# Attention output in groups of four heads instead of two, and the output products one slot later

**Profiler page.** How to read it: one execution, slowest core, us unless ns; L and a number is a source line. 1 busy time by engine, 2 the same in 40 slices (tenths; PEclk the granted TensorE clock), 3 DMA queues, 4 the chain that set the end, 5 groups by cost and what they waited for, 6 DMA issues and landing times.

```text
span 1115.8 us, 26098 instructions
## 1 busy us (share of the span) xinstructions
PE 1074.8 (96%) x9392; PEld 882.7 (79%) x9392; DVE 708.6 (64%) x1798; ACT 810.1 (73%) x2561; POOL 507.0 (45%) x553
## 2 busy tenths in 40 slices
PE   5999999999999899999999999999999999999998
PEld 4777888888688788788888888788877888787786
DVE  7767766666666466756667566765667666655543
ACT  6777867876776586877778677786778767767656
POOL 2344544444544354544545445543545435444533
PEclk9999999999999999999999999999999999999999
DMA  9201000000000000000000000000000000000000
GB/s 262 85 1 43 1 2 5 2 2 6 5 1 7 8 1 5 1 7 7 1 5 2 7 8 1 5 1 13 2 4 3 7 1 1 1 2 1 7 1 13
DMA packets 13557, 15.15 MB, mean 14 GB/s; under 512 B 3252, under 2 KB 11192, under 8 KB 13432
## 3 DMA queue, kind: packets, MB, share of 16 engines
q1 hardware_dynamic: 12776, 11.19, 3.7%
q10 hardware_dynamic: 656, 2.31, 0.7%
HBM read 12.18 MB, written 1.31 MB: 12 GB/s over the span
## 4 chain that ended last, share of the span: by engine, by line
PE 77%; ACT 11%; DVE 7%; issue 5%; DMA 0%; SPq 0%; ACTq 0%; DVEq 0%
PE o_bank L1117 14%; PE s_bank L1062 13%; PE t_bank L1078 12%; PE pa L1014 10%; PE y_bank L1135 6%; ACT prob L560 6%; PE pb L1014 6%; PE pa L1022 3%; ACT pT L575 3%; DVE nmax L737 3%; PE pb L1203 2%; PE pb L1022 2%; ACT qk_hi L587 1%; PE y_bank L1283 1%; PE pa L1215 1%
## 5 line engine op out<-in xcount | busy, mean ns | idle before, releaser
L474 POOL TENSOR_TENSOR prob<-prob,rinv 128x512 f32<-128x512 f32 (+2 forms) x416 | 424.9, 1042 | 578.8 <-DVE rinv L745 578.8
L560 ACT ACTIVATE prob<-s_bank,nmax 128x256 f32<-128x256 f32 (+2 forms) x832 | 382.9, 472 | 230.6 <-DVE nmax L737 229.9
L737 DVE TENSOR_REDUCE nmax<-s_bank 128x2 f32<-128x512 f32 (+2 forms) x416 | 267.2, 684 | 167.0 <-PE s_bank L1062 166.0
L575 ACT ACTIVATE pT<-t_bank 128x512 f32<-128x512 f32 (+1 forms) x416 | 224.2, 601 | 29.1 <-PE t_bank L1078 28.1
L1078 PE MATMUL t_bank<-ident,prob 128*128 128x128 f32 (+2 forms) x1664 | 214.3, 271 | 0.0
L1078 PEld LDWEIGHTS t_bank<-ident,prob 128*128 128x128 f32 (+2 forms) x1664 | 184.8, 141 | 6.7 <-issue 3.6
L1117 PE MATMUL o_bank<-pT,val_buf 128*64 128x256 f32 x1280 | 173.4, 392 | 7.9 <-ACT pT L575 7.6
L560 ACT ACTIVATION_READ_ACCUMULATOR prob<-s_bank,nmax 128x1 f32 (+1 forms) x832 | 168.7, 203 | 0.0
L806 DVE TENSOR_TENSOR qk_lo<-pa,qk_hi 128x512 fp32r<-128x512 f32 x149 | 102.8, 690 | 47.2 <-ACT qk_hi L587 47.2
L745 DVE RECIPROCAL rinv<-rsum 128x2 f32<-128x2 f32 (+1 forms) x416 | 64.8, 161 | 105.1 <-ACT prob L560 103.1
L1117 PEld LDWEIGHTS o_bank<-pT,val_buf 128*64 128x64 f32 x1280 | 77.6, 136 | 59.3 <-ACT pT L575 16.1
(11 more groups left out here) (233 smaller groups left out, 1855.9 us busy)
## 6 DMA issues: line engine op xcount, KB each, us to landing
wo<-in_w_o SPq DMA_DIRECT2D x2, 800.0 KB, 13.1
xs<-in_x SPq DMA_DIRECT2D x8, 160.0 KB, 2.3
second_buf<-in_w_main ACTq DMA_DIRECT2D x2, 640.0 KB, 4.3
out<-o_sb SPq DMA_DIRECT2D x8, 160.0 KB, 1.9
second_buf<-in_w_ctx SPq DMA_DIRECT2D x1, 960.0 KB, 12.3
second_buf<-in_w_rem ACTq DMA_DIRECT2D x2, 480.0 KB, 5.3
ctx_in<-in_ctx SPq DMA_DIRECT2D x8, 96.0 KB, 2.0
wf<-in_w_f SPq DMA_DIRECT2D x1, 400.0 KB
```

The source lines that it names most:

```text
L474: pool.tensor_tensor(p, p, r, ALU.mult).then_inc(sems["norm_ready"], 1)
L560: last = act.activation(prob[0:min(q, P), i % RING, t * k:t * k + k], s_bank[i % 2][0:min(q, P), t * TOK:t * TOK + k], ACT.Exp, bias=nmax[ ...
L575: act.activation(pT[:, i % RINGT, :, 0:width], src, ACT.Copy).then_inc(sems["pT_ready"], 1)
L737: dve.tensor_reduce(nmax[0:q, i % RINGT, :], s_bank[i % 2][0:q, :].rearrange("p (t k) -> p t k", t=2)[:, :, 0:k], AX.X, ALU.max, negate=Tr ...
```

**Timings so far.**

| | before |
|---|---|
| median of 3 runs (lowest to highest) | 1123.81 us (1119.8 to 1124.71) |
| the profiled execution's own time | 1117.81 us |
| its span | 1115.8 us |
| mean granted TensorE clock | 0.997 |
| TensorE matmul busy | 1074.8 us (96%) |
| ScalarE busy | 810.1 us (73%) |
| VectorE busy | 708.6 us (64%) |
| GpSimd busy | 507.0 us (45%) |
| chain that ended last, share on TensorE | 77% |
| value products L1117 for self and cross | x1280, 173.4 us |
| copies of them to `oT`, L754 | x160, 415 ns each |

**Computes.**

```python
# block 1: DIM 160, 20 heads of 64, context width 96, feed-forward 640
def attn(x, ctx, wq, wk, wv, wo, bo):
    q, k, v = heads(x @ wq), heads(ctx @ wk), heads(ctx @ wv)      # 20 heads of 64
    p = softmax(q @ k.T * 64 ** -0.5)
    return merge(p @ v) @ wo + bo
n = layer_norm(x, g1, be1)
x = attn(n, n, wq1, wk1, wv1, wo1, bo1) + x                        # "self"
x = attn(layer_norm(x, g2, be2), context, wq2, wk2, wv2, wo2, bo2) + x   # "cross"
a, gate = split(layer_norm(x, g3, be3) @ w_ff1 + b_ff1)
x = (a * gelu_tanh(gate)) @ w_ff2 + b_ff2 + x

# block 2: 8 heads of 20; the last 4 context tokens are "ca", the other 252 "enc"
hs = mha(x @ Wq, enc @ Wk, enc @ Wv)                               # "enc"
q1 = (ca.T @ Wq_ca)[indices]                                       # 256 rows picked of 96
hs1 = mha(q1, x, x)                                                # "ca"
hs2 = mha(hs1 @ Wq, ca @ Wk_ca, ca @ Wv_ca)
out = (hs + hs2) @ Wout + b_out + x
```

**Change tried.** Self and cross heads are now grouped by four. Their value products run in every second slot, four heads together, into all 512 columns of `o_bank`; one copy of 512 columns takes them to `oT`. That copy moves on VectorE from just behind the maxima to behind the reciprocals of the slot. The output products of both pairs run at the end of the slot after the value products (for the last group of an attention at the end of the same slot). The second pair's `pT` is waited for only ahead of its own products. `pt` is added in three places of the steady table. In the first three tables the fills of the values (`v0` ...) and `ctx` move, and the last table is re-laid: its first stretch of slots without heads has three instead of five, and it has 40 identity matmuls instead of 64. In a slot with both `rowsN` and `lnNT` the affine step comes after the rows.

```diff
 STEADY = [
-    ("self", 0, ["v0+0 qk4+0 low2-2 pt+0", "qk5+0 ff0-2", "qk6+0 ff1-2", ...
+    ("self", 0, ["v0+0 qk4+0 low2-2 pt+0", "qk5+0 ff0-2 pt+0", "qk6+0 ff1-2 pt+0", ...
-    ("cross", -1, [..., "k2_2-1 ln0T+1 res0+1", ...
+    ("cross", -1, [..., "k2_2-1 ln0T+1 res0+1 pt+0", ...
 LAST = [ ...
-    ("enc", -2, ["k2_1+0 v2_1+0 rows1+0", "ln1T+0 v2_2+0 res1+0", "q2_0+0 y2-1 low1+0 ~0,0,10,0", "cq1T-1 x3T-1"]),
+    ("enc", -2, ["k2_1+0 v2_1+0 rows1+0", "ln1T+0 v2_2+0 res1+0", "y2-1 q2_0+0 low1+0", "cq1T-1 x3T-1"]),
...
-    ("enc", -1, ["cq1T+0 - rows2+0", "ln2T+0 - res2+0 ~10,0,0,0", "ff0+0 ff1+0", "ff2+0 cq2-1 ~0,5,0,0"]),
-    ("none", 0, ["ff3+0 ff4+0 ~0,0,6,0", "s2-1 keyT+0 s2exp-1 ~0,5,0,0", "- - s2norm-1", "p2T-1 y2+0 ~0,0,11,0", "c2T-1 x3T+0"]),
-    ("ca", 0, ["q2T+0 c2w-1 ~4,0,0,0", "v2p+0 blocks+0"]),
-    ("enc", 0, ["final-1 -", "- cq2+0 ~0,0,4,0", "s2+0 - s2exp+0 s2norm+0 outres+0", "- p2T+0 ~6,0,0,0"]),
+    ("enc", -1, ["cq1T+0 ln2T+0 rows2+0 ~0,0,10,0", "ff0+0 ff1+0 res2+0", "ff2+0 cq2-1", "ff3+0 ff4+0 ~0,5,0,0"]),
+    ("none", 0, ["s2-1 keyT+0 s2exp-1", "- y2+0 s2norm-1 ~0,5,0,0", "p2T-1 x3T+0 ~0,0,3,0"]),
+    ("ca", 0, ["q2T+0 c2T-1 ~4,0,0,0", "v2p+0 c2w-1"]),
+    ("enc", 0, ["final-1 blocks+0", "- cq2+0 ~0,0,4,0", "s2+0 - s2exp+0 s2norm+0 outres+0", "- p2T+0 ~6,0,0,0"]),
...
+def projected(i):
+    def is_last(g):
+        return UNITS[GROUPS[g][2][-1]][2] == HEADS - 1
+    late, now = ends_group(i - 3), ends_group(i - 2)
+    both = ([late] if late is not None and not is_last(late) else []) + ([now] if now is not None and is_last(now) else [])
+    return [g for g in both if GROUPS[g][0] in ("self", "cross")]
...
                 if kind in ("self", "cross"):
-                    pair = Y_ORDER.index((kind, b)) * PAIRS + h // 2
-                    wait_pos(dve, "wo_done", pair - 1)
-                    dve.tensor_copy(oT[:, pair % 2, :], o_bank[:, 0:TOK]).then_inc(sems["o_ready"], 1)
+                    wait_pos(dve, "wo_done", Y_ORDER.index((kind, b)) * PAIRS + h // 2)
+                    dve.tensor_copy(oT[:].rearrange("p j t -> p (j t)"), o_bank[:, :]).then_inc(sems["o_ready"], 1)
...
-                pe.wait_ge(sems["pT_ready"], members[-1] + 1)
                 wait_pos(pe, "o_ready", g)
+                if kind in ("ca", "enc"):
+                    pe.wait_ge(sems["pT_ready"], members[-1] + 1)
...
+                for j in range(2):
+                    pe.wait_ge(sems["pT_ready"], members[2 * j + 1] + 1)
+                    for c in range(2):
+                        for i in members[2 * j:2 * j + 2]:
+                            h = UNITS[i][2]
+                            last = pe.matmul(o_bank[DH * (h % 2):DH * (h % 2) + DH, j * TOK:(j + 1) * TOK],
+                                             val[:, c, h * DH:(h + 1) * DH], pT[:, i % RINGT, c, :],
+                                             start=(c == 0), stop=(c == 1), skip_group_check=True)
...
-                for t in range(TT):
-                    last = pe.matmul(y_bank[:, t * DIM:(t + 1) * DIM], oT[:, (n * PAIRS + pair) % 2, t * P:(t + 1) * P],
-                                     wo[:, a * PAIRS + pair, :], start=(pair == 0 and t == 0), stop=(pair == PAIRS - 1),
-                                     skip_group_check=True)
-                last.then_inc(sems["wo_done"], 1)
+                for j in range(2):
+                    for t in range(TT):
+                        last = pe.matmul(y_bank[:, t * DIM:(t + 1) * DIM], oT[:, j, t * P:(t + 1) * P],
+                                         wo[:, a * PAIRS + pair + j, :], start=(pair + j == 0 and t == 0),
+                                         stop=(pair + j == PAIRS - 1), skip_group_check=True)
+                    last.then_inc(sems["wo_done"], 1)
...
-                if ended is not None:
-                    project(ended)
+                for g in projected(i):
+                    project(g)
```

More of the change, by code:

```diff
@@ L65 @@
                  "qk6+0 v2+0 stats0+1 wctx1+0", "qk7+0 v3+0 var0+1 lq2+0", "qk8+0 qk9+0 rows0+1", "v4+0 ln0T+1 res0+1",
-                 "- v0+1 low0+1", "qk0+1 v1+1"]),
+                 "- - low0+1", "qk0+1 v0+1"]),
 ]
 SECOND = [
-    ("self", 0, ["qk1+0 v2+0 wq20-1", "qk2+0 v3+0 sum1-1", "qk3+0 v4+0 var1-1 wq21-1", "qk4+0 - rows1-1 lf1-1", "qk5+0 ln1T-1 res1-1",
+    ("self", 0, ["qk1+0 v1+0 wq20-1", "qk2+0 v2+0 sum1-1", "qk3+0 v3+0 var1-1 wq21-1", "qk4+0 v4+0 rows1-1 lf1-1", "qk5+0 ln1T-1 res1-1",
                  "qk6+0 v2_0-1 low1-1", "qk7+0 qk8+0 wf10-1", "qk9+0 k2_0-1 stats0+1 wsmall-1", "q2_0-1 v2_1-1 var0+1 wf11-1",
@@ L161 @@
         continue
-    size = 2 if slot.kind in ("self", "cross") else 4
     for h in (2 * slot.pair, 2 * slot.pair + 1):
         slot.units.append(len(UNITS))
-        if h % size == 0:
+        if h % 4 == 0:
             GROUPS.append((slot.kind, slot.batch, []))
@@ L170 @@
         GROUP.append(len(GROUPS) - 1)
-    if size == 2 and slot.pair == 0:
+    if slot.kind in ("self", "cross") and slot.pair == 0:
         Y_ORDER.append((slot.kind, slot.batch))
+LNS = ("ln0T", "ln1T", "ln2T")
 QK_NAMES = [f"{kind}{c}" for kind in ("qk", "q2_", "k2_") for c in range(10)]
@@ L943, in _ @@
                     maxima(u)
-                if ends_group(i - 2) is not None:
-                    take_o(ends_group(i - 2))
+                ended = ends_group(i - 2)
+                if ended is not None and GROUPS[ended][0] in ("ca", "enc"):
+                    take_o(ended)
                 if slot.due("wk1") is not None:
@@ L961, in _ @@
                 for _, name, b in slot.fills:
-                    take_early(name, b)
+                    if name not in LNS or slot.due(f"rows{name[2]}") is None:
+                        take_early(name, b)
                 due = [(k, slot.due(f"rows{k}")) for k in range(3) if slot.due(f"rows{k}") is not None]
@@ L968, in _ @@
                     inverse(u)
+                for _, name, b in slot.fills:
+                    if name in LNS and slot.due(f"rows{name[2]}") is not None:
+                        affine(int(name[2]), b)
+                if ended is not None and GROUPS[ended][0] in ("self", "cross"):
+                    take_o(ended)
                 if slot.due("wk1r") is not None:
@@ L1106, in values @@
                     return
[L1107 to L1118, removed]
+                if kind == "enc":
+                    for c in range(2):
+                        kk = min(P, k - c * P)
+                        for i in members:
+                            h = UNITS[i][2]
+                            last = pe.matmul(o_bank[PADH * (h % 4):PADH * (h % 4) + PADH, 0:q],
+                                             v2p[0:kk, c, h * PADH:(h + 1) * PADH], pT[0:kk, i % RINGT, c, 0:q],
+                                             start=(c == 0), stop=(c == 1), skip_group_check=True)
+                    last.then_inc(sems["pv_ready"], 1)
+                    return
+                for j in range(2):
+                    pe.wait_ge(sems["pT_ready"], members[2 * j + 1] + 1)
+                    for c in range(2):
+                        for i in members[2 * j:2 * j + 2]:
+                            h = UNITS[i][2]
+                            last = pe.matmul(o_bank[DH * (h % 2):DH * (h % 2) + DH, j * TOK:(j + 1) * TOK],
+                                             val[:, c, h * DH:(h + 1) * DH], pT[:, i % RINGT, c, :],
+                                             start=(c == 0), stop=(c == 1), skip_group_check=True)
                 last.then_inc(sems["pv_ready"], 1)
@@ L1123, in project @@
                 kind, b, members = GROUPS[g]
-                if kind not in ("self", "cross"):
-                    return
                 pair = UNITS[members[0]][2] // 2
```

**Forecast.** The prediction took TensorE to bound the kernel, with matmuls busy for 96% of the span. Its terms, 7 + 6 - 3 + 4, gave 14 us saved, so 1110 us, likely range 1102 to 1121.

**Outcome.** Run time went down by 0.8%.

The changed kernel takes 1110.97 us (median of 8 runs, 1107.59 to 1114.12). The kernel before takes 1118.22 us with all its 8 runs counted (1114.65 to 1124.71); the three runs known beforehand, median 1123.81 us, were among its slower ones. The ratio is 0.992 (95% interval 0.9897 to 0.9943): 0.8% faster.

What follows compares the result with a forecast made beforehand.

Steps and rivals of the forecast that it cites:

- Step 1: Self and cross value products: blocks fall from 160 to 80, each saving 0.09 us of matmul-form change, 7 us in all.
- Step 2: Ahead of the value products: TensorE waits 11.6 us for pT in 30 places, of which 6 us would be saved.
- Step 3: Slots without value products: exponentials' chain less hidden, so the 4.9 us of waits for them may grow by 3 us.
- Step 4: Last table: 24 identity matmuls dropped, worth 5.7 us but partly standing in waits, counted as 4 us for a shorter tail.
- Step 5: First tables: their changes were counted as nothing in the sum.
- The strongest way to the other side: Some 40 short slots: scores wait 0.5 us for exponentials, clock falls in tail, ending near 1130 us; slower chance 0.09.

**Why the prediction came near, and which steps of it failed.**

The forecast was 1110 us, 14 us under the 1123.81 us of the runs then known; measured were 1110.97 us against 1118.22 us, a gain of 7.3 us. The direction held and the time lies in the range, but the size of the gain was about double, and the baseline, 5.6 us lower with more runs, made the time come out close. Two errors cancelled.

**Main cause.** Most of the gain of 0.8% comes from the re-laid tables; grouping value products by four brings nothing by itself and some 2 to 3 us on top of them. With the grouping alone, on the old tables, the kernel took 1.0009 times the time before (0.999 to 1.0027). With the new tables alone, heads in groups of two, it took 0.9915 (0.9885 to 0.9945), which timing cannot tell from the full change with 0.992 (0.9897 to 0.9943). But the executions with the new tables alone had a higher granted clock of TensorE (mean 0.998 against 0.9955). Taken as span times clock over all executions, the new tables alone gain 5.6 us and the full change 8.4 to 8.9 us, so the tables are about two thirds of it. With only the old last table put back the full change took 0.9959 (0.9942 to 0.9975), so about half of the gain is the last table's. The larger terms of that are the third enc slot of its first enc stretch, 8.06 to 5.79 us, where ten identity matmuls went and `y2` now runs ahead of the late input, and the four enc slots up to and with the slots without heads: two took more fills and grew by 2.9 us together (4.15 to 5.31 and 3.84 to 5.56), one shrank from 5.45 to 3.94, and the stretch with the slots without heads fell from 22.24 to 18.23 us.

**Step 1: 7 us from fewer changes of matmul form, all of it reaching the end. It failed there.** The saving in the stream was even larger than said: 16 value entries take 1.87 us where two blocks of 8 took 2.02, so 0.15 us for each of 80 mergers, 12 us in all. What reached the end was nothing on the old tables and some 2 to 3 us on the new ones. The traces show where the rest is lost. Two successive feed-forward slots of 5.45 us each became 4.98 and 5.77 us, a true gain of 0.15. But the third slot of an attention now has neither value nor output products. In the third cross slot TensorE needs less time than the slot's maxima and exponentials: the slot fell from 4.69 to 3.72 us and stopped, with 0.52 us of waiting ahead of the next scores. Two identity matmuls, 0.46 us, put into each of seven such waits left six of the slots at 3.72 and 4.62 us; the seventh, whose wait was 0.28 us, grew by 0.07 us. What is taken from one slot and put into the next only helps while the shorter slot stays above that floor. In the second ca stretch of the last table both slots took 3.83 us before, at the floor, with their value and output products hidden. Now everything falls into the second one, while the first stays at 3.83 us. TensorE's timeline after, for that slot:

```profile
1036.02 1.11 PE L1078 MATMUL s_bank<-second_buf,cq1T 20*96 20x256 f32 x8 [0.61 <-ACT prob L570]
1037.06 1.95 PE L1139 MATMUL o_bank<-pT,val_buf 128*64 128x256 f32 x16
1038.93 0.88 PE L1094 MATMUL t_bank<-ident,prob 96*128 96x96 f32 x8
1040.66 1.35 PE L1157 MATMUL y_bank<-wo,oT 128*128 128x160 f32 x8 [0.84 <-DVE oT L763]
1041.94 1.12 PE L1078 MATMUL s_bank<-k2T,second_buf 20*128 20x252 f32 x8
```

It takes 5.92 us: the slot ahead still ends in a wait of 0.61 us, and the last group's output products stand behind their copy to `oT` for 0.84 us, a copy that the prediction had off the path. A steady period gained only 0.27 us where ten mergers should give 1.5.

**Step 2: 6 us from waits for the transposed probabilities. Its size held, its reach did not.** The waits at self and cross value products fell from 7.6 to 1.4 us, those at enc rose from 4.0 to 5.3 (there the profile after names no releaser), 4.9 us less in all. As with step 1, it was given back in other waits: with the grouping alone these waits fell by 4.8 us and the kernel gained nothing.

**Step 3: 3 us against it from scores that wait for exponentials. Too small.** They grew by 5.8 us, from 4.9 to 10.7, and waits for the low halves of the projections (`qk_lo`) from 4.1 to 8.2 us. Part of it is the change's own: the added early probability copies make VectorE stand 1.83 us at the feed-forward's partner step. Without these copies the full change took 0.9892 (0.9862 to 0.9922) instead of 0.992; the intervals overlap, and at full clock it is 0.6 to 1.0 us less. It is the two copies in self slots that cost; the one in a cross slot, where no feed-forward gate stands behind it, gained 0.27 us a period. The strongest way to the other side had named this chain, with 0.5 us in some 40 slots; there were 23 such waits, 0.47 us on average, where there had been 12.

**Step 4: 4 us from the last table. Its size held:** with the old last table put back, the full change takes 3.7 us more at full clock, and 4.2 us more by slot lengths.

**Step 5: nothing from the first tables. It failed.** They bring 2.6 us with groups of two. With groups of four they are needed: on the old ones two slots grew from 6.18 to 10.01 us and from 6.22 to 8.75 us. A slot without value products left nothing to cover the late layer norm (a wait of 3.3 us where it had been 1.4, and one of 1.8 us where it had been 0.35), and the granted clock fell around both waits. An estimate from the clock puts some 2.8 and 1.7 us of the two slots down to it, so that about 1.0 and 0.8 us of growth are left at full clock. These 1.8 us are close to what the grouping saves on the new tables.

**Still open.** Effects under 3 us are read from slot lengths and spans corrected for the clock, not from timed ratios, whose intervals are about 0.5% wide. The value of the grouping on the new tables, 1.6 to 2.9 us, is a difference of such corrected spans and not a timed verdict. The correction also takes out whatever the change does to the clock itself, and whether the grouping or the tables make its falls rarer or more frequent stays open.

**What to carry to other kernels.**

When a chain of softmax or any other fixed latency runs beside TensorE in every slot, ask of each slot how far TensorE's part lies above that floor before work is bunched into every second one: savings count only in slots above it, and a merger that empties a slot can waste more than it saves. A change that moves work between slots should be tried with the table alone and with the mechanism alone; here the one described first brought nothing alone and 2 to 3 us on the re-laid fills, which brought the rest. When effects are under 1%, compare spans at the same granted clock as well as medians: two kernels with the same ratio differed here by almost 3 us. An early copy on one in-order engine is paid for by whatever stands behind it, here by the gate on ScalarE, then VectorE's partner step and the maxima of the next slot; in a slot without a gate it paid off.

**What the runs showed of the hardware that was not expected.**

The granted clock of TensorE falls to its lower level (1.2 of 2.4 GHz) for short stretches in a kernel that is 96% busy. How much time it spends there changes from one execution to the next, but the places recur in the eight profiled executions. The clock fell in the fourth table's stretch with slots without heads in six of them, in the ca and enc slots of the third table in five, and in the second enc slot of the last table in four. All five kernels with groups of four fell in the first of these places, and one of the three with groups of two; whether the grouping has a part in that is open, since two other executions of the grouped kernel with the old last table had a mean clock of 1.000. The second enc slot of the third table took 6.86 us in the full change, where the clock fell in it, and 5.33 us in the full change without early copies, whose table is the same there and whose clock stayed up: 1.5 us for one such fall. The runs of the full change order themselves by it: 1105.7 us of span at a mean clock of 0.998, 1107.3 at 0.997, 1109.2 at 0.995, 1112.2 at 0.992. That is almost as large as the whole effect studied here. One execution of the new tables without early copies stood at a mean of 0.54 for 18 us.

Busy time of each engine in stretches of 4 us, mean granted clock in the third column from the end, full change:

```profile
372.00:376.00 4.00, 2.56 (x20) 2.15 (x19) 2.42 (x9) 3.38 (x12) 2.37 (x4) 0.95 0.00 0
376.00:380.00 4.00, 4.00 (x24) 4.00 (x23) 1.08 (x4) 0.30 (x1) 0.56 (x1) 0.62 0.00 0
```

and with the grouping alone, around its wait of 3.3 us:

```profile
58.00:61.00 3.00, 0.01 (x2) 0.00 (x0) 2.97 (x5) 2.47 (x10) 2.45 (x3) 0.84 0.00 0
61.00:65.00 4.00, 3.67 (x17) 3.71 (x18) 1.10 (x4) 0.75 (x3) 2.04 (x2) 0.50 0.00 0
```

In both, TensorE had been idle for part of the stretch before its clock fell. The Trainium skill, "TensorE: Matmul & The Clock Gate", section "What's actually happening", ties the clock to how busy the engine has been; these rows agree. But the kernel with the new tables alone had TensorE busy for only 2.33 of 4 us at the same place (372 to 376 us) and kept its full clock, so a thin stretch alone does not decide it.
